# Routed experts through a token table: gathers in, accumulating scatters out

**Profiler page.** The page is one execution under the profiler, slowest core; times in us unless marked ns, Lnnn a source line. Parts: engine busy times, 40 slices in busy tenths (PEclk is TensorE's granted clock), DMA queues, the critical chain, the costliest instruction groups (busy, mean ns, idle before and its releaser), DMA issues. The chain is left out here.

```text
span 6084.0 us, 107448 instructions
## 1 busy us (share of the span) xinstructions
PE 4951.5 (81%) x37184; PEld 2599.4 (43%) x37184; DVE 4323.8 (71%) x5246; ACT 3127.9 (51%) x5396; POOL 935.8 (15%) x886
## 2 busy tenths in 40 slices
PE   6599999999999999999312478224899869999998
PEld 3233333333333333333211256112566647677776
DVE  4589999999999999994641133565444448787776
ACT  2078888888888888889110122001222234444443
POOL 0000000000000000000157300663000003433333
PEclk8589999999999999999556699566999978999998
DMA  6333333223322222220200057332000030000000
GB/s 185 91 104 97 101 101 95 93 93 100 97 84 79 84 78 83 78 79 28 73 30 14 2 177 233 117 103 63 1 1 1 2 113 26 22 25 25 22 25 14
DMA packets 241624, 431.75 MB, mean 71 GB/s; under 512 B 37945, under 2 KB 142410, under 8 KB 239008
## 3 DMA queue, kind: packets, MB, share of 16 engines
q1 hardware_dynamic: 197424, 355.18, 19.0%
q0 software_dynamic: 26928, 62.99, 3.3%
q10 hardware_dynamic: 16896, 8.39, 0.6%
HBM read 329.36 MB, written 133.89 MB: 76 GB/s over the span
## 5 line engine op out<-in xcount | busy, mean ns | idle before, releaser
L579 DVE TENSOR_REDUCE attn_mpart<-attn_ps_max 128x2 f32<-128x1024 f32 x2048 | 2497.5, 1224 | 112.9 <-PE attn_ps_max L617 103.9
L524 ACT ACTIVATE attn_probs<-attn_ps_exp 128x512 f32<-128x512 f32 x4096 | 2220.4, 595 | 341.9 <-PE attn_ps_exp L633 97.0
L617 PE MATMUL attn_ps_max<-attn_keys,attn_quer 54*128 54x512 f32 x4096 | 1497.7, 459 | 82.9 <-DMA attn_keys<-k_laid 55.8
L633 PE MATMUL attn_ps_exp<-attn_quer,attn_keys 54*128 54x512 f32 x4096 | 1497.4, 448 | 24.0 <-issue 14.1
L648 PE MATMUL attn_ps_out<-attn_probs,attn_vals 128*32 128x256 f32 x16384 | 1315.6, 393 | 8.4 <-ACT attn_o_sb L530 7.7
L633 PEld LDWEIGHTS attn_ps_exp<-attn_quer,attn_keys 54*128 54x128 f32 x4096 | 613.6, 185 | 875.2 <-ACT attn_probs L524 837.5
L617 PEld LDWEIGHTS attn_ps_max<-attn_keys,attn_quer 54*128 54x128 f32 x4096 | 601.6, 189 | 124.2 <-DVE attn_mpart L579 63.5
L648 PEld LDWEIGHTS attn_ps_out<-attn_probs,attn_vals 128*32 128x32 f32 x16384 | 324.0, 108 | 748.3 <-issue 394.2
L1353 POOL DMA_INDIRECT rope_rows<-y_rows,slots x256 | 251.8, 984 | 533.2 <-POOLq L55 395.1
L1512 PE MATMUL caus_psO<-vals,caus_probT 128*128 128x256 f32 x1152 | 274.4, 386 | 52.5 <-DVE caus_probT L1587 52.5
L734 POOL DMA_INDIRECT x_rows<-pay,slots x256 | 252.7, 987 | 132.7 <-issue 132.7
(11 more groups left out here) (324 smaller groups left out, 6030.5 us busy)
## 6 DMA issues: line engine op xcount, KB each, us to landing
attn_keys<-k_laid SPq DMA_DIRECT2D x256, 304.0 KB
attn_vals<-v_aug SPq DMA_DIRECT2D x128, 512.0 KB, 15.0
attn_keys<-k_laid SPq DMA_DIRECT2D x256, 128.0 KB
x_rows<-attn_zeros POOLq DMA_DIRECT2D x16, 1280.0 KB, 10.2
exp_x<-x_rows SPq DMA_DIRECT2D x64, 320.0 KB
exp_w1w<-in_w SPq DMA_DIRECT2D x64, 256.0 KB
y_rows<-exp_y SPq DMA_DIRECT2D x64, 256.0 KB
q_laid<-proj_parts SPq DMA_DIRECT2D x32, 256.0 KB
```

The lines of the kernel that those rows point to most:

```text
L524: act.activation(probs[k % 2][:, j, :], ps_exp[bank_of(g, n)][:, :], ACT.Exp).then_inc(exp_done, 1)
L579: dve.tensor_reduce(mpart[i][:, kb, TC * pair + tile::TC * NPR], ps_max[u % 2][:, :, :], AX, ALU.max).then_inc(unit_read, 1)
L617: mm = pe.matmul(ps_max[u % 2][:, h, :], quer[g][half(h), pair, tile * P:(tile + 1) * P], keys[g % 2][half(h), pair, kb * CH:(kb + 1) * CH ...
L633: pe.matmul(ps_exp[bank_of(g, n)][:, :], keys[g % 2][half(h), pair, k * P:(k + 1) * P], quer[g][half(h), pair, :], start=True, stop=True). ...
```

**Timings so far.**

| what | value |
|---|---|
| time, median of 3 runs | 6097.14 us (6092.55 to 6107.55) |
| the profiled execution: its own time, its span | 6085.69 us, 6084.0 us |
| `after_attention`, first and second half | about 2893 to 2971 and 3014 to 3157 |
| `route`, first and second half | about 2971 to 3014 and 3157 to 3212 |
| `shared_expert` | about 3212 to 3529; one chunk of 512 tokens in 17.7 us once the scatters are over (from 3413) |
| `experts` | about 3529 to 3804 |
| `project_rope` | about 3804 to 4227 |
| granted TensorE clock at 3250 to 3300, 3650 to 3700, 4000 to 4050 | 0.60, 1.00, 0.64 |
| TensorE busy in the same three stretches of 50 us | 11.06, 42.01, 15.16 us |
| GpSimd tensor_tensor of 128x512 f32 (L1964) | 1329 ns |
| ScalarE copy of 128x1024 f32 (L787) | 1057 ns |

**Computes.**

```python
topk_idx, topk_w = route(x)                   # 8 of 64 experts for each token
pos = rank of the token among its expert's    # in token order
xe = zeros(64, 256, H).at[expert, pos].set(x, mode='drop')   # 256 places for each expert
h  = silu(einsum('ech,efh->ecf', xe, w1)) * einsum('ech,efh->ecf', xe, w3)
ye = einsum('ecf,ehf->ech', h, w2)
out = segment_sum(where(pos < 256, ye[expert, pos], 0) * topk_w, token)
out = out + shared_expert(x)
```

**Change tried.** The scatters to `x_rows` and the gathers from `y_rows` go away. `route` stores the token rows in token order (`h_rows`) and builds, for each expert and place, the token that sits there: VectorE makes 0/1 masks of the upper and lower four bits of each rank, ScalarE scales one half of them by the tile number, TensorE multiplies them (64 matmuls of 128x256 bf16 for each quarter of 1024 tokens). `shared_expert` turns the table into one list of row numbers for each expert. In `experts` GpSimd gathers each expert's rows with two indirect DMAs and adds its results with two accumulating indirect DMAs into one of two arrays in token order. `project_rope` loads both arrays with plain DMAs; GpSimd sums them and adds them to the residual.

```diff
@@ bias_attention (GpSimd): clears y_acc instead of x_rows
+                for n in range(NACC * 4):
+                    pool.wait_ge(o_copied, n + 1)
+                    pool.dma_start(y_acc[n // 4].rearrange("(p r) d -> p (r d)", p=P)[:, n % 4 * ZCOLS:(n % 4 + 1) * ZCOLS],
+                                   zeros[:, :]).then_inc(cleared, 16)
...
@@ after_attention, route, shared_expert (GpSimd)
-                    scatter_rows(pool, SENT_AFTER, pay, slots, x_rows, scattered)
-                    scatter_rows(pool, SENT_ROUTE, pay_all, slots_all, x_rows, scattered)
-                scatter_rows(pool, SENT_SHARED, pay, slots, x_rows, scattered)
...
@@ route: SyncE, ScalarE, TensorE, VectorE
+                sp.wait_ge(weighted, 1)
+                sp.dma_start(h_rows[half * NH * P:(half + 1) * NH * P, :].rearrange("(n p) d -> p n d", p=P),
+                             pay).then_inc(stored, 16)
...
+                for q in range(NH // NQ):
+                    act.wait_ge(spotted, q + 1)
+                    for n in range(NQ):
+                        row = is_lo[:, 1, :, n, :]
+                        last = act.activation(row, row, ACT.Copy, scale=float(half * NH + q * NQ + n + 1))
+                    last.then_inc(numbered, 1)
...
+                for q in range(NH // NQ):
+                    pe.wait_ge(spotted, q + 1)
+                    pe.wait_ge(numbered, q + 1)
+                    for n in range(NQ):
+                        for g in range(E // NGE):
+                            mine_e = slice(g * NGE, (g + 1) * NGE)
+                            mm = pe.matmul(psB[g // 2][:, g % 2 * (CH // 2):(g % 2 + 1) * (CH // 2)],
+                                           is_hi[:, n, g, :, :].rearrange("p a e -> p (a e)"), is_lo[:, :, :, n, mine_e],
...
+                    mm.then_inc(table_summed, 1)
...
+                for q in range(NH // NQ):
+                    quarter = slice(q * NQ, (q + 1) * NQ)
+                    if q:
+                        dve.wait_ge(table_summed, q)
+                    for a in range(SHI):
+                        dve.tensor_scalar(is_hi[:, :, :, a, :].rearrange("p n g e -> p (n g) e"),
...
+                    for b in range(SLO):
+                        dve.tensor_scalar(is_lo[:, 0, b, :, :], rank_lo[:, quarter, :], float(b), token[:, 0:1],
+                                          ALU.is_equal, ALU.mult)
+                    for b in range(SLO):
+                        last = dve.tensor_scalar(is_lo[:, 1, b, :, :], rank_lo[:, quarter, :], float(b), None, ALU.is_equal)
+                    last.then_inc(spotted, 1)
+
+                dve.wait_ge(table_summed, NH // NQ)
...
@@ experts (GpSimd; the SyncE loads of x and stores of y go away)
+                def gather(e):
+                    if e >= 2:
+
+                        pool.wait_ge(xT_summed, e - 1)
+                        pool.wait_ge(w_picked, e - 1)
+                    for c in range(CT):
+                        pool.indirect_dma_start(out=x[e % 2][:, c, :], out_offset=None, in_=h_rows,
+                                                in_offset=bass.IndirectOffsetOnAxis(
+                                                    ap=slots[:, c, e:e + 1].bitcast(U32), axis=0)
+                                                ).then_inc(x_loaded[e % 2], 16)
+
+                def add(e):
+                    for a in range(CT):
+                        pool.wait_ge(y_copied, CT * (e + 1) + a + 1)
+                        pool.indirect_dma_start(out=y_acc[e % NACC], out_offset=bass.IndirectOffsetOnAxis(
+                            ap=slots[:, a, e:e + 1].bitcast(U32), axis=0), in_=y[e % 2][:, a, :], in_offset=None,
+                            compute_op=ALU.add).then_inc(y_added[e % NACC], 16)
+
+                for e in range(2):
+                    gather(e)
+                for e in range(E):
+                    if e + 2 < E:
+                        gather(e + 2)
+                    add(e)
...
                 def scale(e, t, i):
                     dve.wait_ge(w_picked, e + 1)
-                    dve.wait_ge(y_stored[i], 16 * t)
+                    dve.wait_ge(y_added[i], 16 * CT * t)
...
@@ project_rope (GpSimd; VectorE's sum_rows goes away)
-                    for k in range(TOPK):
-                        pool.indirect_dma_start(out=rows[n % 2][:, k, :], out_offset=None, in_=y_rows,
...
+                def add_experts(c, t, i):
+                    a, tiles = acc[i], xres[:, bass.ds(c * TC, TC), :]
+                    hold(pool, acc_loaded[i], 16 * NACC * (t + 1), pool_passed)
+                    for n in range(1, NACC):
+                        pool.tensor_tensor(a[:, 0, :, :], a[:, 0, :, :], a[:, n, :, :], ALU.add).then_inc(summed, 1)
+                    hold(pool, summed, NACC * c + NACC - 1, pool_passed)
+                    pool.tensor_tensor(a[:, 0, :, :], a[:, 0, :, :], mod_before[:, GB, :].unsqueeze(1).to_broadcast([P, TC, D]),
+                                       ALU.mult).then_inc(summed, 1)
+                    hold(pool, summed, NACC * (c + 1), pool_passed)
+                    pool.tensor_tensor(tiles, tiles, a[:, 0, :, :], ALU.add).then_inc(x_added, 1)
```

More of the change, by code:

```diff
@@ L40 @@
 TAKEN = -1e30
-SPARE = P
-CLEAR_ROWS = 8
+SPARE = CAP
+NACC = 2
+ROWS_ACC = T + SPARE
+ZCOLS = ROWS_ACC * D // P // 4
+SLO = 16
+SHI = CAP // SLO
+NGE = P // SHI
 @contextmanager
@@ L723, in __call__, with after_attention @@
         self.eng.wait_ge(self.semaphore, self.base + self.n)
-SENT_AFTER, SENT_ROUTE, SENT_SHARED = range(0, 9), range(9, 13), range(13, NT)
-def scatter_rows(pool, tiles, pay, slots, x_rows, done):
-    for n in tiles:
-        for k in range(TOPK):
[L734 to L739, removed]
+def after_attention(nc, half, xres, pay, scores, mod, ident, o_rows, w_router):
     with ExitStack() as ctx:
@@ L867, in _, with route @@
                 chunk_pairs(chunk, chunks)(pe)
-def route(nc, half, pay_all, scores_all, slots_all, taken, e_bias, x_rows):
+def route(nc, half, ident, pay_all, scores_all, table, taken, e_bias, h_rows, slot_ids):
     with ExitStack() as ctx:
@@ L878, in route @@
         mine = slice(half * NH, (half + 1) * NH)
-        pay, scores, slots = (a[:, mine, :] for a in (pay_all, scores_all, slots_all))
+        pay, scores = (a[:, mine, :] for a in (pay_all, scores_all))
         NGT = NH * NGRP
@@ L897, in route @@
         pos, fits = sb("pos", [P, NH, E]), open_
-        first_row = sb("first_row", [P, E])
-        spare = sb("spare", [P, 1])
-        key8, none8 = sb("key8", [P, NH, TOPK]), sb("none8", [P, NH, TOPK])
+        rank_i, part_i = sb("rank_i", [P, NH, E], I32), sb("part_i", [P, NH, E], I32)
+        rank_hi, rank_lo = sb("rank_hi", [P, NH, E], BF16), sb("rank_lo", [P, NH, E], BF16)
+        NQ = 8
+        is_hi, is_lo = sb("is_hi", [P, NQ, E // NGE, SHI, NGE], BF16), sb("is_lo", [P, 2, SLO, NQ, E], BF16)
+        token = sb("token", [P, 1])
+        own_block = sb("own_block", [P, NGE])
+        spread, found = sb("spread", [P, CH]), sb("found", [P, E // NGE, 2, SLO])
+        ids = sb("ids", [P, E // NGE, SLO])
+        psB = [pb(f"psB{b}", [P, CH]) for b in range(E // NGE // 2)]
         NBK = NH * E // CH
@@ L903, in route @@
         psS = [pb(f"psS{b}", [P, CH // E, E]) for b in range(NBK)]
-        bias_loaded, const_set, pool_step, step, mask_set, pos_summed, base_step, scattered = (
-            sem(n) for n in ("bias_loaded", "const_set", "pool_step", "step", "mask_set", "pos_summed", "base_step",
-                             "scattered"))
+        bias_loaded, const_set, pool_step, step, mask_set, pos_summed, base_step = (
+            sem(n) for n in ("bias_loaded", "const_set", "pool_step", "step", "mask_set", "pos_summed", "base_step"))
+        weighted, spotted, numbered, table_summed, ids_ready, stored = (
+            sem(n) for n in ("weighted", "spotted", "numbered", "table_summed", "ids_ready", "stored"))
         with nc.Block() as block:
@@ L910, in _ @@
                 sp.dma_start(bias[:, :], e_bias.partition_broadcast(P)).then_inc(bias_loaded, 16)
+                sp.wait_ge(weighted, 1)
+                sp.dma_start(h_rows[half * NH * P:(half + 1) * NH * P, :].rearrange("(n p) d -> p n d", p=P),
+                             pay).then_inc(stored, 16)
+                if half:
+                    sp.wait_ge(ids_ready, 1)
+                    sp.dma_start(slot_ids.rearrange("(g p b) -> p g b", p=P, b=SLO), ids[:, :, :]).then_inc(stored, 16)
+                sp.wait_ge(stored, 32 if half else 16)
+            @block.scalar
+            def _(act):
+                for q in range(NH // NQ):
[4 more added lines that the diff above has]
+                    last.then_inc(numbered, 1)
             @block.gpsimd
@@ L940, in _ @@
                 mm.then_inc(pos_summed, 1)
+                for q in range(NH // NQ):
[6 more added lines that the diff above has]
```

(139 more changed lines are left out.)

75 lines of the change are left out of this document (15 added, 60 removed).

**Estimate beforehand.** The prediction took the stages between bias attention and causal attention to add in length, with `experts` bound by a closed loop: 6097 - 500 + 170 + 545 = 6312 us, forecast 6310, 8 times in 10 between 6160 and 6480.

**After the run.** The edit cost 3.6% of the run time.

The changed kernel takes 6318.2 us (median, 6307.43 to 6329.83) where the kernel before took 6095.96 us in the same sessions: a ratio of 1.0364, 95% interval 1.0347 to 1.038, 222 us slower. The profiled execution took 6323.68 us with a span of 6321.9 us.

The account below looks back on a forecast made before the run.

Parts of the forecast that it names:

- the step that carried the forecast: In `experts`: each expert is a closed loop through GpSimd, TensorE and scaling, 820 us for 64 experts, 545 more than before.
- One expert is a closed loop of 11 to 13.8 us, likeliest 12.8: In `experts`: gathers, landing, turn, first, last, scale and adds follow one another, where 4.2 us an expert were spent.
- The granted clock would be low, 0.60 to 0.64: In `experts`: TensorE is busy for a third of the loop, and such stretches show that granted clock.
- The experts would not overlap: In `experts`: the loop closes, so 64 experts take 12.8 us each, 820 us in all.
- The rival of the prediction: In `experts`: no closed loop, GpSimd's issues set the pace, 320 us, kernel about 5810; faster by over 0.3%: chance 0.12.
- The table in the router costs 170 us: In `route`: masks, copies and matmuls about 18, 8 and 14 us a quarter; four quarters plus table read-out about 170.
- About 500 us go away: Savings in second `after_attention` (143 against 78), `route` (55 against 43), `shared_expert` (317 to 165), `project_rope` (423 to 150).

**Why the prediction was right.**

The forecast was 6310 us and 6318 us were measured. The main cause of the slowdown is the stage of the experts, 275 us before and 866 after, and in it the order of the instructions: GpSimd's gather for the expert after next stands ahead of the add of this expert, TensorE's transposes of those gathered rows stand ahead of this expert's last matrix, and the add waits for that matrix. So the loop closes and each expert pays for all of it in turn, 13.6 us. With nothing changed but the place of the transposes (behind the last matrix) and of ScalarE's copies of their results, which follow the same order, the kernel took 5974 us instead of 6318, and the stage 522 us: there the loop still closes, but over two experts, 15.3 us for both. That is the step that carried the forecast, and it held.

Point by point:

- *One expert is a closed loop of 11 to 13.8 us, likeliest 12.8.* Right in kind (the terms it lists add up to 10.5 us at the lower end, not 11), measured 13.6 us: gathers 2.3, landing 1.9, TensorE 4.7, scaling 0.9, two adds 3.8 us. Two terms were mis-sized. The adds were priced as plain indirect DMAs (1.25 us each), but an accumulating one takes 1.6 us and a gap of 0.3, 1.3 us an expert more or 83 us in all. TensorE was priced at 6.6 us on the lower clock and half of that on the upper, and the 12.8 us leave it about 5.6; it ran at both levels, 4.7 us.
- *The granted clock would be low, 0.60 to 0.64.* It was 0.76 from 3500 to 3700 us. The clock is a term and not the cause: with TensorE kept busy during its wait by 70 extra transposes an expert the granted clock was 1.00 and the kernel about 1% faster, 6235 us. The Trainium skill, "TensorE: Matmul & The Clock Gate", section "HAM oscillation — how this bites in real kernels", says that a wait for data between short bursts of matmuls sends the clock down so that each burst starts slowly. The trace agrees: behind 8.9 us of waiting for the rows the first four matmuls into the hidden layer took 1.91 us, against 1.03 with TensorE kept busy.
- *The experts would not overlap.* The rival of the prediction was an open loop paced by GpSimd's four issues, 64 times 5 us and about 5810 us in all. With plain loads in place of the gathers the kernel did take 5802 us in its one run, at 5.5 us an expert, but GpSimd issues only the two adds there: that the numbers meet is chance. The four issues measured 6.4 us, not 5.
- *The table in the router costs 170 us.* Too large: a quarter of the tokens took 28.4 us, not 40, and the two router stages grew by 110 us, where the prediction, with 12 us off because the scatters go, had 158. The masks took 0.22 us each, where 0.35 was assumed, and the matmuls 9.7 us a quarter, not 14.
- *About 500 us go away.* Right: 67 in the second stage after attention, 161 in the shared expert, 253 in the last stage, and in the router the forecast's 12, which no run shows apart from the table: 493 us. The last stage took 170 us instead of the 150 that were forecast.

That the sum was nearly exact is luck, because its errors cancel: the experts cost 46 us more than forecast, the table 48 us less, the savings were 7 us smaller. The mechanism, the closed loop, was not luck.

One question stays open. In the kernel before, with the scatters running beside them, other engines stood idle for up to 62 us at a time with no releaser in the profile (VectorE 108 us in three waits ahead of the product in the shared expert). Without the scatters these waits are gone, with the same work done. No run tests what held the engines.

**What to carry to other kernels.**

When an in-order queue gets both a prefetch and a store, follow the store's inputs back through the other engines' program order: if they pass through the prefetch just issued, the stage runs at the sum of all latencies, however few instructions there are (this kernel issues 256 indirect DMAs where 512 were, and is 3.6% slower). Look for three engines that wait for one another in a ring, and change the order before the amount of work: here that alone turned 1.036 into 0.979. Then look again, for the loop may only have become longer: here it still closed over two experts. A term taken out of such a loop may not show, since a shorter or emptier loop can change the granted clock; hold the clock (here extra transposes filled TensorE's wait) before concluding that a term is worth nothing: plain writes for the accumulating ones gained nothing alone, and 82 us in the stage with the clock held.

**What the runs showed of the hardware.**

- An accumulating indirect DMA of 128 rows of 1 KB occupies GpSimd for 1.60 us, a plain one of the same rows for 1.00 us; the gap to the next is 0.30 us in both. The rows land later: the Trainium skill, "Perfetto Trace Analysis", section "DMA Instruction — SWDGE (GPSIMD)", says that the profile's end of such an instruction is the end of the descriptors and not of the data. The trace agrees: a gather that ended at 3701.50 let the transposes start at 3703.44, 1.9 us later.
- Taking 1.2 us of GpSimd's time out of a 13.6 us loop lowered TensorE's granted clock from 0.76 to 0.63 and left the time unchanged (ratio 1.0351 against 1.0364). With TensorE kept busy in its wait, 40 transposes that ended 4.3 us ahead of the rows left the loop's first matmuls slow (1.91 us for the four into `exp_psH`); 70, which left about 1 us, made them fast (1.03 us).
- VectorE's additions with both inputs in SBUF slow beside GpSimd's elementwise work. In the last stage, where GpSimd now sums 128x1024 tiles, VectorE's 128x512 additions into `qT` took 1.31 us on average, up to 2.72, where all took 0.69 us in the kernel before. They took 0.69 us in this trace too while GpSimd stood idle, and 1.53 us at 4379.61, under a GpSimd multiplication from 4378.01 to 4380.59. VectorE's products of the same size with one input in PSUM (`rope_turned`) kept their 0.68 to 0.69 us under the same GpSimd work, as at 4378.31.
